# Wider expert weight rings, an end on VectorE, and pair weights copied by ScalarE

## The diff under test

Three things are changed. In the attention, ACT instead of POOL copies the pair weights apart, and DVE instead of ACT copies the third of the transposed banks. The rings get 7 and 5 slots; for this some tiles move (the shared expert's first matrix lies in the ring's slot 0, which the last expert of the first fill then takes, after the shared expert is through). At the end DVE weighs and adds in two fused instructions per tile, and POOL only issues the gathers.

```diff
-S1, S2 = 6, 4
+S1, S2 = 7, 5
+LATE1, LATE2 = S1 - 1, S2 - 1
...
+        SW1 = EWS[:, 0:EW1_WORDS].rearrange("p (k n) -> p k n", k=KD)
...
+        def hidden_slot(e):
+
+            return (e + 1) % S1
+
+        def hidden_loads(e):
+
+            return sum(hidden_slot(x) == hidden_slot(e) for x in range(e + 1))
...
+                                wait(*((pt_drained, 2 * j - 1 + q) if q < 2 else (last_drained, j)))
...
             def load_hidden(e):
-                sp.dma_start(EW1[:, e % S1], A["L0_ffn_expert_w1"][e].rearrange("(k p) n -> p k n", p=128)).then_inc(ew1_loaded[e % S1], 16)
+                sp.dma_start(EW1[:, hidden_slot(e)], A["L0_ffn_expert_w1"][e].rearrange("(k p) n -> p k n", p=128)).then_inc(ew1_loaded[hidden_slot(e)], 16)
...
-            for e in range(max(S1, S2)):
-                if e < S1:
-                    load_hidden(e)
-                if e < S2:
+            for e in range(LATE1):
+                load_hidden(e)
+                if e < LATE2:
                     load_output(e)
...
+            sp.wait_ge(vec_drained, RV.count(("sh", T - 1, 1)))
             for i, r0 in enumerate((0, BLOCK)):
                 sp.dma_start(ROWS[0][r0:r0 + BLOCK], turn_rows[i].partition_broadcast(BLOCK)).then_inc(row_loaded[0], 16)
+            load_hidden(LATE1)
+            sp.wait_ge(vec_filled, RV.count(("so", T - 1)))
+            load_output(LATE2)
...
-                sp.wait_ge(weighed, 4 * t + 4)
+                sp.wait_ge(y_ready, t + 1)
...
@@ gpsimd
-            def weights_of_pair(j):
-                dt, hp = divmod(j, H // 2)
-                if hp == 0:
-                    pool.wait_ge(pairw_loaded[dt % 2], 32 * (dt // 2 + 1))
-                if j >= 3:
-                    pool.wait_ge(p_ready, 2 * (j - 3) + 2)
-                nc.gpsimd.tensor_copy(APART[j % 3], PAIRW[dt % 2][:, :, 2 * hp:2 * hp + 2].rearrange("p s e -> p e s")).then_inc(weights_apart, 1)
-                if hp == H // 2 - 1 and dt + 2 < T:
-
-                    pool.wait_ge(weights_apart, j + 1)
-                    load_pairs(dt + 2)
...
-            weights_of_pair(0)
...
-                if j + 1 < GP:
-                    weights_of_pair(j + 1)
+                if j % (H // 2) == H // 2 - 1 and j // (H // 2) + 2 < T:
+
+                    pool.wait_ge(weights_apart, j + 1)
+                    load_pairs(j // (H // 2) + 2)
...
-            def weigh_tokens(t):
-                pool.wait_ge(gathered[t], 16 * 2)
-                for c in range(2):
-                    nc.gpsimd.tensor_scalar(GOT[:, t, c, :], GOT[:, t, c, :], CW[:, t, c:c + 1], 1.0, ALU.mult, ALU.mult).then_inc(weighed, 1)
-                pool.wait_ge(weighed, 4 * t + 2)
-                nc.gpsimd.tensor_tensor(GOT[:, t, 0, :], GOT[:, t, 0, :], GOT[:, t, 1, :], ALU.add).then_inc(weighed, 1)
-                pool.wait_ge(weighed, 4 * t + 3)
-                nc.gpsimd.tensor_tensor(MX[:, t, :], GOT[:, t, 0, :], MX[:, t, :], ALU.add).then_inc(weighed, 1)
-
...
-                if t:
-                    weigh_tokens(t - 1)
-            weigh_tokens(T - 1)
...
@@ scalar
+                    def weights_of_pair(j):
+                        dt, hp = divmod(j, H // 2)
+                        if hp == 0:
+                            act.wait_ge(pairw_loaded[dt % 2], 32 * (dt // 2 + 1))
+                        if j >= 3:
+                            wait(p_ready, 2 * (j - 3) + 2)
+                        nc.scalar.copy(APART[j % 3], PAIRW[dt % 2][:, :, 2 * hp:2 * hp + 2].rearrange("p s e -> p e s")).then_inc(weights_apart, 1)
+
+                    weights_of_pair(0)
...
-                            for q in range(3):
+                            for q in range(2):
                                 wait(pt_filled, 3 * (j - 2) + q + 1)
-                                to = PT[:, q, 0:4, :] if q < 2 else PT[:, :, 4, :]
-                                nc.scalar.copy(to, PT_BANKS[q][0:P, 0:(4 if q < 2 else 2) * P].rearrange("p (s d) -> p s d", d=P)).then_inc(pt_drained, 1)
+                                nc.scalar.copy(PT[:, q, 0:4, :], PT_BANKS[q][0:P, 0:4 * P].rearrange("p (s d) -> p s d", d=P)).then_inc(pt_drained, 1)
+                        if j + 1 < GP:
+                            weights_of_pair(j + 1)
...
@@ vector
+                    def take_last_blocks(j):
+                        wait(pt_filled, 3 * j + 3)
+                        if j >= 1:
+                            wait(agg_filled, j)
+                        V.tensor_copy(PT[:, :, 4, :], PT_BANKS[2][0:P, 0:2 * P].rearrange("p (e d) -> p e d", d=P)).then_inc(last_drained, 1)
+
...
                             V.reciprocal(rden[:, i:i + 2], rden[:, i:i + 2]).then_inc(rden_ready, 1)
+                            if j >= 2:
+                                take_last_blocks(j - 2)
...
+            for t in range(T):
+                dve.wait_ge(gathered[t], 16 * 2)
+                then(V.scalar_tensor_tensor(out=MX[:, t, :], in0=GOT[:, t, 0, :], scalar=CW[:, t, 0:1], in1=MX[:, t, :], op0=ALU.mult, op1=ALU.add))
+                V.scalar_tensor_tensor(out=MX[:, t, :], in0=GOT[:, t, 1, :], scalar=CW[:, t, 1:2], in1=MX[:, t, :], op0=ALU.mult, op1=ALU.add)\
+                    .then_inc(y_ready, 1)
```

More of the change, by code:

```diff
@@ L211, in gps_layer @@
         ZG = EXPB[0:P, :].rearrange("p (t d) -> p t d", t=T)
-        XAGAIN = QK[0:P].rearrange("p a k n -> p (a k n)")[:, 0:T * D].rearrange("p (t d) -> p t d", t=T)
+        XAGAIN = QK[0:P].rearrange("p a k n -> p (a k n)")[:, 2400:2400 + T * D].rearrange("p (t d) -> p t d", t=T)
         QT, KT = QK[:, 0], QK[:, 1]
@@ L267, in gps_layer @@
         s_filled, s_drained, pt_filled, pt_drained = sem("s_filled"), sem("s_drained"), sem("pt_filled"), sem("pt_drained")
+        last_drained = sem("last_drained")
         agg_filled, agg_drained, weights_apart = sem("agg_filled"), sem("agg_drained"), sem("weights_apart")
         assert offset["W"] == offset["ARENA"] + 4 * 10240
[L274 to L278, removed]
+        FREE = nc.alloc_sbuf_tensor_at("FREE", [128, 2392], F32, offset=offset["QK"])
+        SW2 = FREE[:, 0:1536].rearrange("p (k n) -> p k n", k=KI)
+        SB1 = FREE[0:P, 1536:2304]
         SB2 = ATTRS[0:P, 768:1280]
[L280 to L285, removed]
+        GATEB = FREE[0:P, 2304:2320]
+        SACT = FREE[0:P, 2320:2328]
+        GATEW = FREE[:, 2328:2392].rearrange("p (k e) -> p k e", k=KD)
+        EWS = nc.alloc_sbuf_tensor_at("EWS", [128, S1 * EW1_WORDS + S2 * EW2_WORDS], F32, offset=offset["QK"] + 4 * 2392)
         EW1 = EWS[:, 0:S1 * EW1_WORDS].rearrange("p (s k n) -> p s k n", s=S1, k=KD)
+        SW1 = EWS[:, 0:EW1_WORDS].rearrange("p (k n) -> p k n", k=KD)
         EW2 = EWS[:, S1 * EW1_WORDS:].rearrange("p (s k n) -> p s k n", s=S2, k=KI)
@@ L299, in gps_layer @@
         UC = [EXPB[:, 1792 + s * 384:1792 + (s + 1) * 384] for s in range(2)]
-        ROWS = [nc.alloc_sbuf_tensor_at("ROWS0", [128, RW], F32, offset=offset["ROWB"])[:, :], YTFREE[:, 0:RW], FREE[:, 0:RW]]
+        ROWS = [YTFREE[:, r * RW:(r + 1) * RW] for r in range(3)]
+        GATHERED = nc.alloc_sbuf_tensor_at("GATHERED", [BLOCKS, RW], F32, offset=offset["ROWB"])[:, :]
         EB1, EACT = [r[:, 0:2 * NI] for r in ROWS], [r[:, 2 * NI:RW] for r in ROWS]
@@ L339, in gps_layer @@
         STORES, STORESF = TRB[:, 966:968].bitcast(I32), TRB[:, 968:970]
-        GATHERED = ROWS[0][0:BLOCKS]
         BLKS1 = TRB[:, 744:744 + BLOCKS].bitcast(I32)
@@ L344, in gps_layer @@
         ROUND = TRB[:, 864:864 + BLOCKS]
+        BLKE = TRB[:, 984:984 + BLOCKS]
         PASTF = TRB[:, 912:928]
         PAST1, PAST2 = TRB[:, 928:944].bitcast(I32), TRB[:, 944:960].bitcast(I32)
-        GOT = ARENA[0:P, 0:T * 2 * D].rearrange("p (t c d) -> p t c d", t=T, c=2)
+        GOT = EWS[0:P, 3 * EW1_WORDS:3 * EW1_WORDS + T * 2 * D].rearrange("p (t c d) -> p t c d", t=T, c=2)
         PRM = sb("PRM", [NE + 1, 8])
@@ L365, in gps_layer @@
         gathered = [sem(f"gathered{t}") for t in range(T)]
-        o_filled, o_drained, weighed, outputs_stored, y_stored = sem("o_filled"), sem("o_drained"), sem("weighed"), sem("outputs_stored"), sem("y_stored")
+        o_filled, o_drained, y_ready, outputs_stored, y_stored = sem("o_filled"), sem("o_drained"), sem("y_ready"), sem("outputs_stored"), sem("y_stored")
         XT_BANK, H_BANK, TT_BANK, O_BANK = [banks[0], banks[1]], [banks[2:4], banks[4:6]], banks[6], banks[7]
@@ L659, in probs_turned @@
                             if j:
-                                wait(pt_drained, 3 * j - 2 + q)
+                                wait(*((pt_drained, 2 * j - 1 + q) if q < 2 else (last_drained, j)))
                             for i, (e, t) in enumerate([(q, t) for t in range(4)] if q < 2 else [(0, 4), (1, 4)]):
@@ L667, in gather_messages @@
                         hp = j % (H // 2)
-                        wait(pt_drained, 3 * j + 3)
+                        wait(pt_drained, 2 * j + 2)
+                        wait(last_drained, j + 1)
```

(19 more changed lines are left out.)

## What the kernel has to compute

```python
# graph attention: edges are summed into a 625 x 625 x 8 table, then dense by head
logits = einsum('ehd,ehd->eh', q[src], k[dst])       # plus edge weights
agg = segment_sum(v[src] * softmax_over_edges(logits))
...
# feed-forward: 16 experts, top 2 of each token
h = xf @ shared_w1 + shared_b1
z = swiglu5(h) @ shared_w2 + shared_b2
w, idx = top_k(softmax(xf @ gate_w + gate_b), 2)     # w normalised to sum 1
he = einsum('nd,edh->enh', xf, expert_w1) + expert_b1
oe = einsum('enh,ehd->end', swiglu5(he), expert_w2) + expert_b2
y = sum over the two chosen experts of w * oe
out = x + y + z
```

## The kernel as it stood

| what | us |
|---|---|
| median of 3 runs | 1226.78 (1225.69 to 1228.71) |
| the profiled execution's own time | 1228.6 |
| its span | 1226.7 |
| last 16 steps of the head-pair attention, on DVE | 707.0 to 801.1 |
| one of these steps where POOL is not copying (the last) | 3.65 |
| one turn of the expert stage at its steady pace | 8.80 |
| token transposes of a turn, and of the third turn after it, around the gap | 1114.2 and 1153.0 |
| last turn with tokens stored, first gather issued | 1187.2 |
| PE's last matmul (a turn without tokens) | 1199.7 |
| last store of output issued | 1224.0 |
| ACT copy 128x1536, 128x768 (float32, from SBUF) | 1.46, 0.83 |
| ACT copy of a transposed bank, 125x500, 125x250 | 0.58, 0.38 |
| ACT exponential, DVE maximum, POOL scaling, each 125x625 | 0.81, 0.81, 0.91 |
| one gather issue on POOL | 1.2 to 1.3 |

### Its profile

The page is one execution under the profiler, slowest core; times in us unless marked ns, Lnnn a source line. Parts: engine busy times, 40 slices in busy tenths (PEclk is TensorE's granted clock), DMA queues, the critical chain, the costliest instruction groups (busy, mean ns, idle before and its releaser), DMA issues.

```text
span 1226.7 us, 15515 instructions
## 1 busy us (share of the span) xinstructions
PE 1077.8 (88%) x5833; PEld 776.6 (63%) x5833; DVE 712.3 (58%) x1261; ACT 530.4 (43%) x893; POOL 357.1 (29%) x277
## 2 busy tenths in 40 slices
PE   3998998799999989899999777879999988997991
PEld 2854657788888355689889555568987643443330
DVE  7555757866672668564445799957435562442440
ACT  2353644433233556354323355545440124674660
POOL 6003000045433444544303477720000040000028
PEclk9998998899999989999999888989999789998995
DMA  8985101133223111122329243021320943689833
GB/s 240 260 216 206 61 1 35 35 71 71 59 75 101 5 2 2 2 71 70 76 88 242 86 113 83 4 76 69 134 69 23 391 120 105 214 287 362 291 95 108
DMA packets 97480, 141.65 MB, mean 115 GB/s; under 512 B 47379, under 2 KB 47501, under 8 KB 96783
## 3 DMA queue, kind: packets, MB, share of 16 engines
q1 hardware_dynamic: 38798, 84.03, 20.2%
q0 software_dynamic: 49568, 40.52, 15.2%
q10 hardware_dynamic: 9042, 16.13, 4.2%
HBM read 111.57 MB, written 28.88 MB: 115 GB/s over the span
## 4 chain that ended last, share of the span: by engine, by line
PE 67%; DVE 19%; ACT 5%; DMA 3%; issue 3%; POOL 2%; ACTq 1%; SPq 0%; POOLq 0%; DVEq 0%
PE bank L476 18%; PE bank L737 13%; PE bank L837 6%; PE bank L465 6%; PE bank L541 5%; PE bank L547 3%; PE bank L851 3%; PE bank L565 3%; DVE YT L1682 3%; DVE negmax L1706 2%; PE bank L764 2%; DMA EWS<-in_L_ffn_expert_w_dram 2%; DVE YT L1698 1%; PE bank L588 1%; PE bank L800 1%
## 5 line engine op out<-in xcount | busy, mean ns | idle before, releaser
L1013 POOL DMA_INDIRECT pair_table<-ATTRS,idx x80 | 170.2, 2127 | 306.7 <-DMA pair_table<-ATTRS,idx 188.7
L476 PE MATMUL bank<-YHIGH,WHIGH 128*128 128x314 f32 (+1 forms) x576 | 180.8, 314 | 13.3 <-DVE YLOW L1472 5.5
L476 PE MATMUL bank<-YHIGH,WLOW 128*128 128x314 f32 (+1 forms) x576 | 177.5, 308 | 0.0
L476 PE MATMUL bank<-YLOW,WHIGH 128*128 128x314 f32 (+1 forms) x576 | 177.5, 308 | 0.0
L476 PEld LDWEIGHTS bank<-YHIGH,WHIGH 128*128 128x128 f32 x576 | 110.2, 191 | 17.7 <-issue 11.9
L837 PE MATMUL bank<-EWS,ZB 128*64 x288 | 102.0, 498 | 9.7 <-ACT EW1B L1371 8.8
L476 PEld LDWEIGHTS bank<-YLOW,WHIGH 128*128 128x128 f32 x576 | 109.9, 191 | 0.2
L476 PEld LDWEIGHTS bank<-YHIGH,WLOW 128*128 128x128 f32 x576 | 109.8, 191 | 0.0
L1298 ACT ACTIVATE ARENA<-bank,COLS 128x314 f32<-128x314 f32 (+1 forms) x96 | 49.7, 522 | 120.0 <-PE bank L476 120.0
L737 PE MATMUL bank<-WHIGH,HTHIGH 128*125 128x512 f32 x240 | 96.0, 400 | 0.0
L737 PE MATMUL bank<-WHIGH,HTLOW 128*125 128x512 f32 x240 | 95.3, 397 | 0.0
(11 more groups left out here) (357 smaller groups left out, 2305.6 us busy)
## 6 DMA issues: line engine op xcount, KB each, us to landing
EWS<-in_L_ffn_expert_w_dram SPq DMA_DIRECT2D x16, 1536.0 KB, 15.1
W<-in_L_mix_W_dram SPq DMA_DIRECT2D x16, 1024.0 KB, 5.3
EWS<-in_L_ffn_expert_w_dram SPq DMA_DIRECT2D x16, 768.0 KB, 12.9
pair_table<-zero POOLq DMA_DIRECT2D x5, 2441.4 KB, 43.6
ARENA<-pair_table POOLq DMA_DIRECT2D x5, 2187.5 KB, 11.4
W<-in_L_gnn_W_dram SPq DMA_DIRECT2D x8, 1024.0 KB, 5.3
slot_in<-zero POOLq DMA_DIRECT2D x18, 256.0 KB, 3.5
slot_out<-EXPB ACTq DMA_DIRECT2D x18, 256.0 KB, 5.1
```

The costliest lines, as they stand in the source:

```text
L476: ins = pe.matmul(b[:, 0:n], Wp[:, w, k, m * 128:(m + 1) * 128], X[:, k, n0:n0 + n], start=(k == 0 and i == 0), stop=(k == KD - 1 and i == 2))
L1013: pool.indirect_dma_start(out=pair_table[:, :], out_offset=bass.IndirectOffsetOnAxis(ap=idx[:, j:j + 1], axis=0), in_=VC[:, j, :], in_offs ...
```

## On the chip

New time over old: 0.9695, so faster.

The changed kernel takes 1190.26 us (median of 4 runs, 1187.82 to 1191.45) against 1227.47 us for the kernel before: 0.9695 of it, with a 95% interval of 0.9675 to 0.9716. That is 37 us less.

A forecast was written before the change was run, and what follows sets the result against it. DVE, held by GpSimd's copies, was taken to bound the attention, PE short of weights the expert stage, GpSimd's weighing the end. Separate gains add: 1226.8 - 18 - 8 - 16 = 1185 us, between 1173 and 1202.

The forecast's parts named there:

- VectorE bounds the attention and is held by GpSimd's copies: Head-pair attention: DVE busy 29.62 of 30 us, much of it waiting while GpSimd copies run; without them about 4.1 us.
- A step will then take about 4.8 us: Head-pair attention: a step about 4.8 us, by PE's 4.7, ScalarE about 4.3; 16 to 18 steps give 18 us.
- the pair copy: ScalarE's copy of the pair weights in each attention step, estimated at 1.2 us from its 0.83 and 1.46 us copies.
- the clock of 0.89: Head-pair attention: PE's 24.41 of 30 us busy make 4.7 us a step at a clock of 0.89.
- The wider rings: Expert stage: 12 us are lost to weight loads; one more expert in each ring was taken to gain 8 us.
- The term for the bytes: Expert stage: one more expert in each ring, 2.36 MB, is 6.4 us of DMA at 369 GB/s, fetched in emptier time.
- The addition of 1.6 us: Expert stage: what the forecast gain of 8 us holds beyond the 6.4 us of DMA; no number was given for it.
- From the first gather to the end: Kernel end: GpSimd only issues gathers, DVE adds; some 23 us after the first gather instead of 39.5, gain 16 us.
- The issues: Kernel end: GpSimd issues ten gathers in about 14 us.
- the landing of the last one: Kernel end: the last gather lands in about 5 us, after which DVE adds and the store goes out.
- the turn without tokens: Expert stage's end: DVE must finish this turn first, at about 1200.5, which hides under the gathers.
- The way to a slower kernel: Attention: in-order ScalarE becomes the chain, 8 us a step, costing 38 us against gains of 24, about 1241 us; slower: 0.03.

## Review

### Why the prediction was right in its total, and where its steps missed

The time fell by 37.2 us, from 1227.47 to 1190.26 us. Three causes that do not touch each other made it, each measured by putting it alone into the kernel before: the copy of the pair weights moved from GpSimd to ScalarE, together with one bank copy moved from ScalarE to VectorE (17.0 us), the final weighing moved from GpSimd to VectorE (14.2 us) and one more expert in each weight ring (6.65 us). Their sum is 37.9 us. The main one is the first: GpSimd's strided copies, 2.4 or 3.0 us in each step, had held VectorE, the fullest engine of the attention, in its product of two SBUF tiles or in an instruction on 125x2 elements. A copy of nearly that form, 2.0 us long, given back to GpSimd in the changed kernel without any engine of the attention waiting for its result, brought the step from 5.01 to 5.67 us, VectorE to 29.5 of 30 us busy, and the attention from 103.5 to 115.2 us, where it had taken 121.0 before.

- *VectorE bounds the attention and is held by GpSimd's copies.* Right, and shown by that run: a product beside the copy took 2.50 instead of 0.80 us and ended 0.7 us after it.
- *A step will then take about 4.8 us, by PE's 4.7, with ScalarE at 4.3; 18 us in all.* The size came out (17.6 us less in the attention; put in alone, 17.0 us in the total, 14.1 of it in the attention and 3.3 in the stretch behind it; a step takes 5.0 us), the bound did not. ScalarE is busy 30.00 of 30 us and is the chain, step after step, 4.9 us of its own work. The term that was mis-sized is the pair copy: estimated at 1.2 us from ScalarE's copies of neighbouring elements, it takes 2.52 us, because it reads every eighth element. With neighbouring elements it took 1.25 us and the step 4.29. PE was priced at the clock of 0.89 that it had before; in the changed kernel the clock was granted at 1.00 from 700 us on, and PE was busy for 24.8 of 30 us with 6 steps in them, 4.1 us each. Two errors, ScalarE too cheap and PE too dear, gave nearly the right step: that its size came out is luck.
- *The wider rings take 8 of the 12 us that PE loses in the expert turns while weights are on their way: 6.4 us for the bytes, and some more.* The term for the bytes fits: with the wider rings alone the kernel took 6.65 us less (4.3 to 9.0), and the expert turns took 158.8 to 161.0 us in five traces with them against 165.6 to 166.3 in three without, 4.6 to 7.5 us less. The addition of 1.6 us, for which no number was given, does not show in the turns of any of these traces. In the changed kernel the turns took 161.0 us, 4.6 less than before. With 5.5 MB less to load for the late experts nearly all of the rest of the gap was gone, and they took 153.7.
- *From the first gather to the end 23 instead of 39.5 us, 16 us less.* It takes 25.9, 13.6 less, and with this part alone in the kernel before the total fell by 14.2 us. What was gained is GpSimd's four weighing instructions, which had stood between the gathers. The issues had their right price: 14.3 us pass from the first to the tenth, one every 1.5 to 1.85 us. The term that was mis-sized is the landing of the last one, put at about 5 us: it came 7.24 us after its issue, and 7.0 to 8.3 us in the other traces with ten gathers in a row, where the kernel before showed 5.3 with gathers spread over 27 us. What makes it longer was not tested. That VectorE would be done with the turn without tokens in time held.
- *The way to a slower kernel: ScalarE, in order, becomes the new chain at 8 us a step.* It did become the chain, but at 4.9 us a step and not 8.

### What to carry to other kernels

When VectorE shows an instruction on a few elements that takes microseconds, look at what GpSimd does in the same moment: the cost of an operation on GpSimd can be paid by VectorE, and moving it can pay even if the engine that takes it becomes the bound. Price a copy by its stride, not by its elements alone: here reading every eighth element cost twice the time on both ScalarE and GpSimd. When a total moves less than expected, compare the stages first; with half of the late expert loads left out, the turns were 7.3 us shorter and the total only 2.8 us, as the attention of that run happened to be 3.4 us longer.

### What the runs showed of the hardware

- A GpSimd copy within SBUF and a VectorE product of two SBUF tiles did not share the time. A product behind the start of a copy ended 0.7 us after the copy (740.57 and 741.25 us), about its own length; a copy that began 0.18 us behind a product took 3.0 instead of 2.44 us. One product that began 0.39 us ahead of a copy, by the trace, was held all the same. The VectorE maximum out of PSUM, with one SBUF input, kept its 0.8 us wholly beside a copy.
- Reading every eighth fp32: GpSimd 2.0 ns an element against 1.02 (2.00 us for 1000, 2.44 us for 1250 where it did not start behind a product), ScalarE 2.0 against 1.0 (2.52 and 1.25 us for 1250).
- PE's granted clock in the attention differs between runs of the same code: from 700 us on 1.00 in all 15 us slices of the changed kernel, and 0.89 to 0.98 in five of the seven slices from 700 to 805 us of the run with half of the late expert loads, whose attention has the same instructions; there two steps took 6.5 instead of 4.9 us and the stage 106.9 instead of 103.5 us. Whether the clock made the longer steps or followed them was not tested.
